# Second expert layer: the products of two token tiles interleaved, matmul by matmul

## The diff under test

`second(Q, i, ms)` issued all three products of a tile for one m and then the next m, and took the tiles one after the other. `second_pair(Q, i, ms)` takes tiles i and i + 1: for each m and each of the three products it issues the matmul of tile i and then that of tile i + 1, with the same moving rows. It waits ahead of the first of them for what both tiles need. Tiles 8 and 9 keep `second` except in the last quarter. The order of VectorE and ScalarE is as it was.

```diff
--- before.py
+++ after.py
@@ -2269,6 +2269,24 @@
                     if m == 3:
                         ins.then_inc(used, 1)
 
+            def second_pair(Q, i, ms):
+
+                pair = (i, i + 1)
+                for m in ms:
+                    for tile in pair:
+                        if m == 0 and (Q or tile >= Y_BANKS):
+                            t.wait_ge(y_added, y_count(Q, tile - Y_BANKS) if tile >= Y_BANKS else
+                                      y_count(Q - 1, LATE + tile if tile < NT - LATE else Y_BANKS + tile))
+                    if m % 2 == 0:
+                        t.wait_ge(w2_lo, 2 * Q + m // 2 + 1)
+                    t.wait_ge(lo_cut, max(cut(2 * Q + m // 2, b, m % 2) for tile in pair for b in tile_blocks(tile)))
+                    for p, (stat, mov) in enumerate(((hhi, w2hi), (hhi, w2lo), (hlo, w2hi))):
+                        for tile in pair:
+                            ins = t.matmul(g.psum[0:TR, tile % Y_BANKS, :], stat[:, m, tile * TR:(tile + 1) * TR],
+                                           mov[:, m // 2, m % 2, :], start=m == 0 and p == 0, stop=m == 3 and p == 2)
+                            if m == 3 and p == 2:
+                                ins.then_inc(used, 1)
+
             def first_layer(G):
                 Q = G // 2
                 t.wait_ge(w_lo, 3 * G)
@@ -2291,10 +2309,7 @@
                     t.wait_ge(active, activated(G - 1, 2, 1))
                 multiply(G, B1, 15, True).then_inc(product, 1)
                 if G > 1 and G % 2:
-                    second(Q, 0, (0,))
-                    second(Q, 1, (0,))
-                    second(Q, 0, (1,))
-                    second(Q, 1, (1,))
+                    second_pair(Q, 0, (0, 1))
                 elif Q:
                     second(Q - 1, LATE, range(4))
                 t.wait_ge(mixed, summed(G, "T12"))
@@ -2373,12 +2388,12 @@
                 if G == 1:
                     t.wait_ge(branched, 2)
                 if G % 2:
-                    for i in range(2 if Q else 0, Y_BANKS):
-                        second(Q, i, (0, 1))
-                    for i in range(Y_BANKS):
-                        second(Q, i, (2, 3))
-                    for i in range(Y_BANKS, NT if Q == LASTQ else LATE):
-                        second(Q, i, range(4))
+                    for i in range(2 if Q else 0, Y_BANKS, 2):
+                        second_pair(Q, i, (0, 1))
+                    for i in range(0, Y_BANKS, 2):
+                        second_pair(Q, i, (2, 3))
+                    for i in range(Y_BANKS, NT if Q == LASTQ else LATE, 2):
+                        second_pair(Q, i, range(4))
 
         @block.vector
         def _(v):
```

## The computation

```python
def _L1_ffn_ref(x, rw, rb, w1, b1, w2, b2):
    ...
    leaf_probs = _leaf_probs(flat_x, rw, rb)
    h = jnp.einsum('nd,edh->neh', flat_x, w1) + b1[None]
    h = jax.nn.gelu(h, approximate=False)
    y = jnp.einsum('neh,ehd->ned', h, w2) + b2[None]
    out = jnp.einsum('ned,ne->nd', y, leaf_probs)
    return out.reshape(b, s, dim)
```

## The kernel as it stood

| | us |
|---|---|
| median of 3 runs | 2203.04 |
| lowest, highest | 2202.9, 2203.47 |
| span of the profiled execution | 2203.3 |
| TensorE matmul busy | 2134.1 (97%) |
| TensorE weight load busy (beside the matmuls) | 1874.0 (85%) |
| VectorE busy | 1544.1 (70%) |
| ScalarE busy | 1083.6 (49%) |
| second layer, 3 x 1280 matmuls of 128x512, busy | 503.9 + 505.0 + 505.2 |

### Profiler output for the unedited kernel

The page is one execution under the profiler, slowest core; times in us unless marked ns, Lnnn a source line. Parts: engine busy times, 40 slices in busy tenths (PEclk is TensorE's granted clock), DMA queues, the critical chain, the costliest instruction groups (busy, mean ns, idle before and its releaser), DMA issues.

```text
span 2203.3 us, 30580 instructions
## 1 busy us (share of the span) xinstructions
PE 2134.1 (97%) x10662; PEld 1874.0 (85%) x10662; DVE 1544.1 (70%) x2664; ACT 1083.6 (49%) x2032; POOL 592.1 (27%) x1036
## 2 busy tenths in 40 slices
PE   8999985899999999999999999999999999999999
PEld 8999964597688888888888888888888888888888
DVE  8964575464876677777777776677777777776665
ACT  6952352453644454445554544454445555544453
POOL 4500001111133322223332233322223332233320
PEclk9999985999999999999999999999999999999999
DMA  2002022510111111111111111111111111111111
GB/s 66 2 10 68 1 87 84 160 33 30 34 48 39 44 39 39 39 62 39 39 39 44 48 48 44 39 39 39 46 56 39 39 44 39 48 53 39 39 39 57
DMA packets 71022, 101.35 MB, mean 46 GB/s; under 512 B 5847, under 2 KB 41255, under 8 KB 70871
## 3 DMA queue, kind: packets, MB, share of 16 engines
q1 hardware_dynamic: 67523, 93.70, 13.6%
q0 software_dynamic: 3040, 5.19, 0.8%
q10 hardware_dynamic: 308, 0.51, 0.1%
HBM read 91.63 MB, written 7.74 MB: 45 GB/s over the span
## 4 chain that ended last, share of the span: by engine, by line
PE 76%; DVE 0%; issue 0%; ACT 0%
PE psum L690 25%; PE psum L691 25%; PE psum L692 25%; PE psum L2345 1%; PE psum L2236 0%; PE psum L2226 0%; ACT w_forms_hi L2077 0%; ACT f_rows L684 0%; DVE x_rows L2525 0%; DVE stats L653 0%; PE psum L2243 0%; DVE norm_shift L646 0%; DVE x_rows L2492 0%; DVE hidden L2409 0%; ACT w_forms_hi L2075 0%
## 5 line engine op out<-in xcount | busy, mean ns | idle before, releaser
L690 PE MATMUL psum<-w_hi,hidden_hi 128*125 128x512 f32 x1280 | 503.9, 394 | 2.4 <-issue 2.4
L692 PE MATMUL psum<-w_hi,hidden_lo 128*125 128x512 f32 x1280 | 505.2, 395 | 0.0
L691 PE MATMUL psum<-w_lo,hidden_hi 128*125 128x512 f32 x1280 | 505.0, 395 | 0.0
L691 PE MATMUL psum<-x_forms_lo,w_forms_hi 128*128 128x418 f32 x1260 | 445.4, 353 | 0.0
L2492 DVE SCALAR_TENSOR_TENSOR x_rows<-psum,leaf_by_token,x_rows 125x512 f32<-125x512 f32 x320 | 234.0, 748 | 255.2 <-PE psum L692 255.2
L2018 POOL TENSOR_TENSOR w_forms<-w_raw 128x128 f32<-128x128 f32 x189 | 104.8, 583 | 1121.8 <-PE psum L692 579.5
L2116 ACT ACTIVATE hidden<-psum 128x418 f32<-128x418 f32 x315 | 162.0, 514 | 488.1 <-PE psum L692 485.9
L690 PEld LDWEIGHTS psum<-w_hi,hidden_hi 128*125 128x125 f32 x1280 | 237.8, 186 | 58.8 <-issue 2.7
L692 PEld LDWEIGHTS psum<-w_hi,hidden_lo 128*125 128x125 f32 x1280 | 237.1, 185 | 59.1
L691 PEld LDWEIGHTS psum<-w_lo,hidden_hi 128*125 128x125 f32 x1280 | 237.5, 186 | 54.4
L2465 DVE TENSOR_TENSOR hidden_lo<-hidden,hidden_hi 128x418 fp32r<-128x418 f32 (+1 forms) x384 | 255.2, 691 | 21.2 <-ACT hidden_hi L2138 21.2
(11 more groups left out here) (381 smaller groups left out, 3438.8 us busy)
## 6 DMA issues: line engine op xcount, KB each, us to landing
w_raw<-in_w SPq DMA_DIRECT2D x127, 512.0 KB, 3.7
expert_raw<-in_experts SPq DMA_DIRECT2D x8, 1024.0 KB, 5.8
expert_results_d<-expert_results SPq DMA_DIRECT2D x16, 160.0 KB, 4.8
c_rows_d<-c_rows SPq DMA_DIRECT2D x10, 250.0 KB
x_rows<-in_x SPq DMA_DIRECT2D x5, 448.0 KB
W_raw<-in_gnn_W SPq DMA_DIRECT2D x4, 512.0 KB, 4.4
W_raw<-in_gnn_W SPq DMA_DIRECT2D x1, 2048.0 KB, 9.4
b_by_token<-in_b SPq DMA_DIRECT2D x8, 256.0 KB, 3.8
```

The source lines that it names most:

```text
L690: t.matmul(out, stat[0], mov[0], start=start, stop=False, skip_group_check=again)
L691: t.matmul(out, stat[0], mov[1], start=False, stop=False, skip_group_check=again)
L692: return t.matmul(out, stat[1], mov[0], start=False, stop=stop, skip_group_check=again)
```

## Measured

Slower: a run takes 2.1% more time than it did.

| | before | after |
|---|---|---|
| median, us | 2203.47 (5 runs, 2202.9 to 2206.06) | 2251.05 (5 runs, 2248.82 to 2253.08) |
| profiled execution, span, us | 2203.3 | 2247.0 |
| TensorE matmul busy | 2134.1 (97%) | 2142.0 (95%) |

The kernel became slower: the ratio is 1.0214, with a 95% interval of 1.0203 to 1.0224. The matmuls kept their number (10662) and their width.

What follows compares the result with a forecast made beforehand. The prediction took TensorE to bound the changed part: 31 waits of 1.5 us (46 us), nothing from alternation, and 0.4 us at the end; 2203.0 + 46.9 gives 2250. It predicted 2249 us, between 2232 and 2256.

Steps and rivals of the forecast that it cites:

- TensorE bounds the stretch, so a wait lands on the end in full: From 1400 to 2190 us TensorE is busy all the time, so an added wait adds its full length.
- The size of one wait: Tiles 4 and 5 wait for banks 0 and 1: 1.5 us per expert quarter followed by another, 31 x 1.5 = 46 us.
- Alternating the banks and sharing the moving rows gives nothing: Second-layer matmuls: nothing expected from alternation; old starts 0.22 us apart across a bank change, 0.24 within one bank.
- the way in which the time was to end at 2194 us: 512-column matmuls drop from 0.231 to 0.213 us, 3840 give back 70 us, waits grow 14 us; faster by over 0.2%: 0.08.
- The other waits are met with time to spare: Waits for the hidden remainders are met with a microsecond or so to spare.
- At the end the last two additions close up: +0.4 us: At the kernel's end the last two additions follow each other closely, adding 0.4 us.

## Looking back

### Why the prediction was right

The forecast was 2249 us (2232 to 2256) and the kernel took 2251.05 us; the kernel before took 2203.47 us in the same runs.

**The main cause.** The kernel is slower because tile 4, which before needed only bank 0 free, now waits together with tile 5 for bank 1, and VectorE frees bank 1 only behind 3 us of weight remainders. TensorE, busy 100% of the expert stretch before, is held back once a quarter, 31 times, by 1.38 us: 42.8 us of the 47.6 us lost. It is shown from both sides. With that wait alone put into the old kernel, no matmul moved, the time rose by 42.6 us (ratio 1.0195). With all matmuls interleaved but the addition of tile 1 ahead of the weight remainders, the kernel took 2206.6 us, 2.5 us more than the old kernel took on the same chip, and TensorE waited for none of these additions.

**TensorE bounds the stretch, so a wait lands on the end in full.** Right. The block of 84 second-layer matmuls at the end of a quarter's odd group grew from 19.45 to 20.87 us, and a quarter (two groups) from 50.8 to 52.2 us. Interleaved but without the wait, the block takes 19.49 us: that is the 1.38 us again, as a mean of 30 quarters. VectorE and ScalarE were idle for more of the stretch than before. The granted clock stayed at 1.00 in the stretch.

**The size of one wait: forecast 1.5 us, measured 1.38.** The forecast took the end of the second addition at 1.25 us behind the moment when tile 4 was due, added 0.05 us for a later start of the first addition, and 0.2 us for a weight load that can no longer run ahead. In the trace after, the addition ends 1.21 us behind the due time (1547.45 against 1546.24): 0.04 too much. The first addition did start later, 5.51 us behind the block's first matmul where it had been 5.15, but the large weight remainder still starts 6.85 us behind it: it had been waiting 0.28 us for ScalarE before, and this slack took up the delay, so the 0.05 us did not come. From the end of the addition to the matmul's place in its rhythm 0.17 us passed, 0.03 less than forecast. Together the term was too large by 0.12 us, 3.7 us over 31 waits. The weight loads show 1.55 us idle and the matmuls 1.13 us for the same event, since a load normally runs ahead of its matmul and the shown end of a matmul is later than the next one's start; neither is the loss, which is read from starts alone.

The Trainium skill's page "TensorE: Matmul & The Clock Gate" says, in the section "Architectural detail: the array is 16× 32×32, not 1× 128×128", that TensorE can take a weight load ahead of matmuls in flight. The trace after agrees: over the experts a load starts together with the matmul ahead of its own (0.003 us later in the median), but for the places right behind the 31 waits, where it starts 0.07 us after the addition has ended, and behind 7 waits of 0.2 us in first layers.

**Alternating the banks and sharing the moving rows gives nothing: right as to gain, but it has a small price.** The forecast put this term at zero, as it read from the old timeline that a change of bank made no difference to the distance of starts. The two kernels that differ only in the interleaving, both with the early second addition, took 2206.64 and 2203.77 us: 2.9 us more for interleaving; the traces show about 0.08 us a quarter (2.5 us) and 0.9 us at the end. A matmul of 512 columns still takes 0.232 us from start to start. So the way in which the time was to end at 2194 us, a matmul of 0.213 us once the banks alternate, did not happen. (Its sum was rough as well: it let all 3840 matmuls of the second layer gain, but 3096 are interleaved, and 31 waits of 0.4 us are 12 us and not 14.) What costs the 0.08 us was not settled.

The Trainium skill's page "TensorE: Matmul & The Clock Gate" gives, in the section "Back-to-back issue gap", N / 2.4 + 2.5 ns, 216 ns for 512 columns, as the distance of isolated matmuls, and a shorter one, 131 ns, for streams in real kernels. Here it is 232 ns at a granted clock of 1.00, interleaved or not, so the measurement decides and the 16 ns above the formula are not explained by accumulation into one bank.

**The other waits are met with time to spare.** Right. With only tiles 4 and 5 taken apart again, the kernel took 2206.7 us and TensorE waited nowhere in the second layer.

**At the end the last two additions close up: +0.4 us.** Right for the additions, but only half of what the end costs. The last addition finishes 1.61 us after the last matmul's start with pairs, and 1.19 us without. The rest of the program takes another 0.5 us longer: from the issue of the last store to the end it is 2.85 us where it was 2.34. The four stores of the last two tiles are now issued within 1.4 us (2243.15 to 2244.59); whether that is why the last store took longer was not tested. From the last matmul's start to the end of the program it is 4.8 us in place of 3.9: 0.9 us.

The sum then: 42.8 us of waits, 2.5 us of interleaving, 0.9 us at the end, 46.2 us, against 47.6 us between the medians (44.7 to 49.4 by the interval of the ratio). The forecast's own sum was 46.9 us, with 31 x 1.5 = 46.5 us for the waits (it prints 46, and 2250 where it then says 2249). The mechanism was the forecast one, but that the sum came this close was in part luck: the wait was taken 3.7 us too large, the price of the interleaving 2.5 us and that of the end 0.5 us too small.

### What to carry to other kernels

When work on two buffers is interleaved, both are needed at the time of the first, and the earlier one is released at the time of the second: ask for each pair when its second buffer comes free, and what stands ahead of that on the engine that frees it. Here the second release lay behind 3 us of unrelated work, 2 us of it one long instruction; with one addition moved ahead of it 2.5 us of the 47.6 us were left, and the same move in the old kernel cost nothing (2203.8 against 2204.2 us). Before interleaving for the sake of the banks, look at starts in the old trace where the bank changes anyway: here they were as far apart as where it doesn't, and there was nothing to win.

### What the runs showed of the hardware

Matmuls that alternate between two PSUM banks, with the same moving rows twice running, were not faster than three in a row into one bank: 0.232 us from start to start for 512 columns both ways. I had expected exactly no difference, and there is a slight one against it, 0.08 us in a quarter of 50.8. It does not go by the number of interleaved matmuls: the block of 84 takes 0.04 us longer, an interleaved block of 12 takes 0.01 us longer, and the 12 matmuls of tile 8, which are not interleaved in either kernel, take 0.04 us longer. Where it comes from no run shows.

A wait of 1.4 us once in 52 us left the granted clock of TensorE at 1.00 throughout the experts.
